# Attention and gated-FFN kernel on one core: another prologue for TensorE (products on ones, and the mixing weights in 16 chunks over 128 rows)

### What is the reference?

```python
h = gelu(embedding @ W0 + b0); h = gelu(h @ W1 + b1)
att = softmax(h @ W2 + b2)                           # 32 x 8
agg_w = einsum('bk,koi->boi', att, weight)           # 32 x 64 x 64: the mixing weights
y = einsum('boi,bih->boh', agg_w, x) + (att @ bias_k)[:, :, None]
q, k, v = (sign_with_mean_abs(bv) for bv in (bv_q, bv_k, bv_v))
attn = where(causal, sigmoid(4 * scale * (y*q) @ (y*k).T), 0)   # 4 heads of 256
x = x + attn @ (y*v)
c = grouped_conv(x, 9 taps, 4 groups) + c_weight @ cond + fside
gate = softmax over the 16 best of 64 experts of (c @ Wq.T) @ keys.T
x = x + ((c @ A.T) * gate) @ B.T * 2
```

### What was edited?

ones is filled first and has a semaphore of its own, so that the products on ones can start before the other constants are there. WARM goes from (6, 4) to (8, 5), and one product of 64 columns on ones follows each of the first two layers. The mixing weights are cut into 16 chunks of 256 columns instead of 4 of 1024: att16 has 16 chunks x 8 kernels = 128 rows, each form is made by four products of 256 columns instead of two of 512, and pack_m has 128 rows.

```diff
--- before.py
+++ after.py
@@ -51,16 +51,18 @@
 SCALING = 2.0
 LOWEST = -3.0e38
 FILL = (6, 4)
-WARM = (6, 4)
+WARM = (8, 5)
+NARROW = 64
 PIECES = 4
 ROUTER_AT = (1, 4)
-CH = 4
+CH, CS = 4, 4
 CW = S * S // CH
+SW = CW // CS
 
 
 
 PACK_P = {"emb_t": B, "w0": P, "w1": P, "w2": NK, "b0": 1, "b1": 1, "bq": 2 * H, "bk": 2 * H, "bv": 2 * H, "cw_t": S, "keys_t": E}
-PACK_M = {"wk_t": CW, "wk_n": CW, "b2": NK, "fside": S, "bias_k": S}
+PACK_M = {"wk_t": SW, "wk_n": SW, "b2": NK, "fside": S, "bias_k": S}
 
 
 def columns(pack):
@@ -93,7 +95,7 @@
 
         ident = sb("ident", [P, P])
         ones = sb("ones", [P, P])
-        chunk_mask = sb("chunk_mask", [CH * NK, CH])
+        chunk_mask = sb("chunk_mask", [P, CS * CH])
         mask_st = sb("mask_st", [P, S])
         mask_ts = sb("mask_ts", [P, S])
 
@@ -109,15 +111,15 @@
         qk = sb("qk", [P, 2 * H])
 
         pp = sb("pp", [P, sum(PACK_P.values())])
-        pm = sb("pm", [CH * NK, sum(PACK_M.values())])
+        pm = sb("pm", [P, sum(PACK_M.values())])
         cp, cm = columns(PACK_P), columns(PACK_M)
         bqkv = pp[:, cp["bq"].start:cp["bv"].stop].rearrange("p (a t) -> p a t", a=3)
         h0 = sb("h0", [P, B])
         h1 = sb("h1", [P, B])
         lg = sb("lg", [B, 4, NK])
         lgs = sb("lgs", [B, 4])
-        att_rep = sb("att_rep", [B, CH, NK])
-        att4 = sb("att4", [CH * NK, CH, B])
+        att_rep = sb("att_rep", [B, CH * CS, NK])
+        att16 = sb("att16", [P, CS * CH, B])
         bias_sb = sb("bias_sb", [B, 2, S])
         bqk_t = sb("bqk_t", [P, 4, 3, 2 * H])
         bqk_a = sb("bqk_a", [P, 3, H])
@@ -174,6 +176,7 @@
         toep_in = sem("toep_in")
         a_in = [sem(f"a_in{i}") for i in range(PIECES)]
         b_in = [sem(f"b_in{i}") for i in range(PIECES)]
+        ones_rdy = sem("ones_rdy")
         const_step = sem("const_step")
         consts = sem("consts")
         cond_mm = sem("cond_mm")
@@ -389,20 +392,23 @@
 
         @block.gpsimd
         def _(pool):
+            nc.gpsimd.memset(ones[:], 1.0).then_inc(ones_rdy, 1)
             nc.gpsimd.memset(ident[:], 0.0).then_inc(const_step, 1)
             nc.gpsimd.memset(chunk_mask[:], 1.0).then_inc(const_step, 1)
             nc.gpsimd.memset(mask_st[:], 0.5).then_inc(const_step, 1)
             nc.gpsimd.memset(mask_ts[:], 0.5).then_inc(const_step, 1)
-            nc.gpsimd.memset(ones[:], 1.0)
             pool.wait_ge(const_step, 4)
             nc.gpsimd.affine_select(out=ident[:], in_=ident[:], compare_op=ALU.not_equal, fill=1.0,
                                     base=0, pattern=[[-1, P]], channel_multiplier=1)
 
-            nc.gpsimd.affine_select(out=chunk_mask[:], in_=chunk_mask[:], compare_op=ALU.is_ge, fill=0.0,
-                                    base=0, pattern=[[-NK, CH]], channel_multiplier=1).then_inc(const_step, 1)
+            nc.gpsimd.affine_select(out=chunk_mask[:].rearrange("p (s c) -> p s c", s=CS),
+                                    in_=chunk_mask[:].rearrange("p (s c) -> p s c", s=CS), compare_op=ALU.is_ge, fill=0.0,
+                                    base=0, pattern=[[-NK, CS], [-NK * CS, CH]], channel_multiplier=1
+                                    ).then_inc(const_step, 1)
             pool.wait_ge(const_step, 5)
-            nc.gpsimd.affine_select(out=chunk_mask[:], in_=chunk_mask[:], compare_op=ALU.is_ge, fill=0.0,
-                                    base=NK - 1, pattern=[[NK, CH]], channel_multiplier=-1
+            nc.gpsimd.affine_select(out=chunk_mask[:].rearrange("p (s c) -> p s c", s=CS),
+                                    in_=chunk_mask[:].rearrange("p (s c) -> p s c", s=CS), compare_op=ALU.is_ge, fill=0.0,
+                                    base=NK - 1, pattern=[[NK, CS], [NK * CS, CH]], channel_multiplier=-1
                                     ).then_inc(const_step, 1)
             for j, lo in enumerate((0, S)):
                 rows = slice(lo, lo + S)
@@ -473,7 +479,7 @@
                 qs = slice(i * Q // PIECES, (i + 1) * Q // PIECES)
                 act.dma_start(a_raw[:, qs], a_t[:, qs]).then_inc(a_in[i], 16)
             act.dma_start(toep_sb[:], toep).then_inc(toep_in, 16)
-            act.wait_ge(const_step, 5)
+            act.wait_ge(ones_rdy, 1)
             nc.scalar.activation(th[:, 0, 0:1], ones[:, 0:1], ACT.Gelu)
 
             act.wait_ge(pp_in, 16)
@@ -589,7 +595,7 @@
             dve.wait_ge(pp_in, 16)
             dve.wait_ge(pm_in, 16)
             dve.wait_ge(cond_mm, 3)
-            nc.vector.tensor_tensor(lg[:, 0, :], ps_c[0][0:B, 0:NK], pm[:, cm["b2"]], ALU.add).then_inc(cond_dve, 1)
+            nc.vector.tensor_tensor(lg[:, 0, :], ps_c[0][0:B, 0:NK], pm[0:B, cm["b2"]], ALU.add).then_inc(cond_dve, 1)
             dve.wait_ge(cond_dve, 1)
             nc.vector.reduce_max(lgs[:, 0:1], lg[:, 0, :], AX.X).then_inc(cond_dve, 1)
             dve.wait_ge(cond_dve, 2)
@@ -597,18 +603,18 @@
             dve.wait_ge(cond_act, 3)
             nc.vector.reciprocal(lgs[:, 2:3], lgs[:, 1:2]).then_inc(cond_dve, 1)
             dve.wait_ge(cond_dve, 4)
-            nc.vector.tensor_scalar(att_rep[:], lg[:, 2:3, :].to_broadcast([B, CH, NK]),
+            nc.vector.tensor_scalar(att_rep[:], lg[:, 2:3, :].to_broadcast([B, CH * CS, NK]),
                                     lgs[:, 2:3], None, ALU.mult).then_inc(cond_dve, 1)
 
             dve.wait_ge(cond_mm, 4)
             dve.wait_ge(const_step, 10)
-            nc.vector.tensor_tensor(att4[:], ps_c[1][0:CH * NK, 0:B].unsqueeze(1).to_broadcast([CH * NK, CH, B]),
-                                    chunk_mask[:].unsqueeze(2).to_broadcast([CH * NK, CH, B]),
+            nc.vector.tensor_tensor(att16[:], ps_c[1][:, 0:B].unsqueeze(1).to_broadcast([P, CS * CH, B]),
+                                    chunk_mask[:].unsqueeze(2).to_broadcast([P, CS * CH, B]),
                                     ALU.mult).then_inc(cond_dve, 1)
             dve.wait_ge(cond_mm, 6)
             dve.wait_ge(bind_mm, 1)
             nc.vector.tensor_copy(bias_sb[:, 0, :], ps_s[0:B, 0:S]).then_inc(cond_dve, 1)
-            nc.vector.tensor_tensor(bias_sb[:, 1, :], ps_s[0:B, S:2 * S], pm[:, cm["fside"]],
+            nc.vector.tensor_tensor(bias_sb[:, 1, :], ps_s[0:B, S:2 * S], pm[0:B, cm["fside"]],
                                     ALU.add).then_inc(cond_dve, 1)
 
             nc.vector.reduce_sum(bqk_a[:], ps_s[:, 2 * S:2 * S + 6 * H].rearrange("p (a h j) -> p a h j", a=3, j=2),
@@ -845,42 +851,46 @@
 
         @block.tensor
         def _(pe):
-            def keep_busy(products):
+            def keep_busy(products, width=P):
 
 
                 for _ in range(products):
-                    nc.tensor.matmul(ps_t[:, 0:P], ones[:], ones[:], start=True, stop=True)
+                    nc.tensor.matmul(ps_t[:, 0:width], ones[:], ones[:, 0:width], start=True, stop=True)
 
             emb = pp[:, cp["emb_t"]]
-            pe.wait_ge(const_step, 5)
+            pe.wait_ge(ones_rdy, 1)
             keep_busy(WARM[0])
             pe.wait_ge(pp_in, 16)
             nc.tensor.matmul(ps_y[0][:, 0:B], pp[:, cp["w0"]], emb, start=True, stop=True).then_inc(cond_mm, 1)
+            keep_busy(1, NARROW)
             pe.wait_ge(cond_act, 1)
             nc.tensor.matmul(ps_y[1][:, 0:B], pp[:, cp["w1"]], h0[:], start=True, stop=True).then_inc(cond_mm, 1)
+            keep_busy(1, NARROW)
             pe.wait_ge(cond_act, 2)
             nc.tensor.matmul(ps_c[0][0:B, 0:NK], h1[:], pp[:, cp["w2"]], start=True, stop=True).then_inc(cond_mm, 1)
             keep_busy(WARM[1])
             pe.wait_ge(cond_dve, 5)
             pe.wait_ge(const_step, 6)
-            nc.tensor.matmul(ps_c[1][0:CH * NK, 0:B], att_rep[:].rearrange("b c k -> b (c k)"),
+            nc.tensor.matmul(ps_c[1][:, 0:B], att_rep[:].rearrange("b c k -> b (c k)"),
                              ident[0:B, 0:B], start=True, stop=True).then_inc(cond_mm, 1)
 
             pe.wait_ge(pm_in, 16)
-            pe.wait_ge(const_step, 10)
             pe.wait_ge(qk_abs, 1)
             nc.tensor.matmul(ps_s[:, 2 * S:2 * S + 6 * H], ones[:], bqk_t[:, 0].rearrange("p a t -> p (a t)"),
                              start=True, stop=True).then_inc(bind_mm, 1)
             pe.wait_ge(cond_dve, 6)
-            nc.tensor.matmul(ps_s[0:B, 0:S], att4[0:NK, 0, :], pm[0:NK, cm["bias_k"]],
+            nc.tensor.matmul(ps_s[0:B, 0:S], att16[0:NK, 0, :], pm[0:NK, cm["bias_k"]],
                              start=True, stop=True).then_inc(cond_mm, 1)
             nc.tensor.matmul(ps_s[0:B, S:2 * S], emb, pp[:, cp["cw_t"]], start=True, stop=True).then_inc(cond_mm, 1)
 
             for form, bank in (("wk_t", ps_z), ("wk_n", ps_c)):
                 for j in range(2):
-                    at = cm[form].start + j * 512
-                    nc.tensor.matmul(bank[j][:], att4[:].rearrange("r c b -> r (c b)"),
-                                     pm[:, at:at + 512], start=True, stop=True).then_inc(cond_mm, 1)
+                    for s in range(2):
```

(9 more changed lines are left out.)

### What did one profiled run look like?

How to read it: one execution, slowest core, us unless ns; L and a number is a source line. 1 busy time by engine, 2 the same in 40 slices (tenths; PEclk the granted TensorE clock), 3 DMA queues, 4 the chain that set the end, 5 groups by cost and what they waited for, 6 DMA issues and landing times.

```text
span 383.1 us, 7420 instructions
## 1 busy us (share of the span) xinstructions
PE 366.7 (96%) x2575; PEld 339.7 (89%) x2575; DVE 224.5 (59%) x591; ACT 90.2 (24%) x178; POOL 115.2 (30%) x89
## 2 busy tenths in 40 slices
PE   6978779999999999999999999999999999999996
PEld 5477779898999999898989999998989999998884
DVE  0467776555674837555665748475656647383542
ACT  4413422213040402222130403022131304030100
POOL 6044033242424041332424240422424241412010
PEclk9999889999999999999999999999999999999999
DMA  7565414151423315141514233241514142312302
GB/s 275 205 174 225 111 32 101 62 127 43 122 39 124 56 68 110 70 115 41 136 26 138 43 100 72 73 112 68 117 41 130 28 141 44 86 25 65 48 29 82
DMA packets 34766, 35.46 MB, mean 93 GB/s; under 512 B 8440, under 2 KB 27040, under 8 KB 34720
## 3 DMA queue, kind: packets, MB, share of 16 engines
q1 hardware_dynamic: 33408, 30.22, 30.2%
q10 hardware_dynamic: 1344, 5.06, 3.6%
HBM read 17.22 MB, written 9.46 MB: 70 GB/s over the span
## 4 chain that ended last, share of the span: by engine, by line
PE 84%; DVE 1%; ACT 0%; issue 0%; DVEq 0%
PE ps_c L945 14%; PE ps_z L963 8%; PE ps_z L995 8%; PE ps_z L1000 8%; PE ps_z L996 8%; PE ps_z L976 8%; PE ps_z L964 8%; PE ps_s L912 7%; PE ps_y L900 6%; PE ps_y L931 5%; PE ps_t L984 2%; PE ps_s L920 2%; PE ps_t L971 1%; PE ps_y L963 1%; PE ps_y L976 1%; PE ps_y L964 1%
## 5 line engine op out<-in xcount | busy, mean ns | idle before, releaser
L451 POOL TENSOR_TENSOR c_lo<-c_sb,c_hi 128x1024 fp32r<-128x1024 f32 x16 | 38.5, 2406 | 157.2 <-ACT c_hi L561 157.2
L963 PE MATMUL ps_z<-a_hi,c_hi 128*128 128x264 f32 x240 | 64.8, 302 | 2.7 <-ACT c_hi L561 2.7
L945 PE MATMUL ps_c<-toep_sb,xg 128*128 128x128 f32 x512 | 62.3, 275 | 0.0
L964 PE MATMUL ps_z<-a_lo,c_hi 128*128 128x264 f32 x240 | 61.2, 285 | 0.0
L945 PEld LDWEIGHTS ps_c<-toep_sb,xg 128*128 128x128 f32 x512 | 59.7, 192 | 0.0
L437 POOL TENSOR_TENSOR kT<-yT,qk 128x512 f32<-128x512 f32 x32 | 32.6, 1040 | 88.8 <-DVE yT L660 88.8
L794 DVE TENSOR_TENSOR o_sb<-ps_z,x_sb 128x512 f32<-128x512 f32 x32 | 22.1, 692 | 62.3 <-PE ps_z L1000 62.3
L995 PE MATMUL ps_z<-b_hi,zt_hi 128*128 128x512 f32 x128 | 51.0, 398 | 0.8 <-ACT zt_hi L554 0.8
L996 PE MATMUL ps_z<-b_lo,zt_hi 128*128 128x512 f32 x128 | 50.2, 392 | 0.0
L963 PEld LDWEIGHTS ps_z<-a_hi,c_hi 128*128 128x128 f32 x240 | 45.8, 191 | 2.9 <-issue 2.8
L964 PEld LDWEIGHTS ps_z<-a_lo,c_hi 128*128 128x128 f32 x240 | 45.9, 191 | 0.0
(11 more groups left out here) (134 smaller groups left out, 554.1 us busy)
## 6 DMA issues: line engine op xcount, KB each, us to landing
xg<-x_sb SPq DMA_DIRECT2D x128, 64.5 KB, 2.5
x_sb<-in_x SPq DMA_DIRECT2D x16, 512.0 KB, 3.5
out<-o_sb SPq DMA_DIRECT2D x32, 256.0 KB, 2.0
raw<-in_a_t ACTq DMA_DIRECT2D x4, 528.0 KB, 9.0
bias_bc<-bias_d SPq DMA_DIRECT2D x16, 128.0 KB, 2.9
raw<-in_b_t ACTq DMA_DIRECT2D x4, 512.0 KB, 7.2
toep_sb<-in_toep ACTq DMA_DIRECT2D x1, 512.0 KB, 10.6
agg_t<-c_sb SPq DMA_DIRECT2D x4, 128.0 KB, 3.7
```

The source lines that it names most:

```text
L451: nc.gpsimd.tensor_tensor(c_lo[:], c_sb[:], c_hi[:].bitcast(F32), ALU.subtract).then_inc(clo_rdy, 1)
L945: last = nc.tensor.matmul(ps_c[j][:, g * P:(g + 1) * P], xg[:, j, g, k:k + M], toep_sb[:, g, k, :], start=(k == 0), stop=(k == 1))
L963: nc.tensor.matmul(bank, c_hi[:, q, :], a_hi[:, q, cols], start=(q == 0), stop=False)
L964: nc.tensor.matmul(bank, c_hi[:, q, :], a_lo[:, q, cols], start=False, stop=False)
```

### How fast was the old version?

| what | value |
|---|---|
| time, median of 3 | 383.51 us (383.45 to 384.12) |
| the profiled execution | 384.97 us, span 383.1 us |
| TensorE matmul busy | 366.7 us, 96% of the span |
| VectorE, GpSimd, ScalarE busy | 59%, 30%, 24% |
| mean granted TensorE clock | 0.99 |

### What was predicted before the run?

TensorE, busy for nearly the whole span, was taken as the bound, so an earlier steady loop shortens the time. Gains of 1.0 + 1.1, about 2.1 us off 383.5, gave 381.4 us, between 379.2 and 383.7.

### Faster or slower?

Run time went down by 0.98%.

The changed kernel takes 380.16 us (median of 18 runs, 377.55 to 382.89), the kernel before 383.49 us beside it (18 runs, 382.74 to 385.95). The ratio is 0.9902, 95% interval 0.9878 to 0.9926: 1.0% faster, 3.3 us by the medians and 3.8 us by the ratio. The profiled execution took 380.59 us with a span of 378.7 us, 4.4 us less than the span before.

A forecast was written before the change was run, and what follows sets the result against it.

The forecast's parts named there:

- 128 rows raise the clock, and 32 do not: Prologue mixing products on TensorE: 128 rows deep, they reach full speed at about 14 us; the second form halves, giving 1.8 us.
- The step on VectorE: Prologue: VectorE waits for the second form before the low parts of A (3.57 us); about 1.0 us gained there.
- The wider masked multiply: Prologue, counted against the gain: 0.28 us before, estimated 0.7 us after; with other additions 0.4 to 1.0 us, 0.8 counted.
- vb caps the gain: First attention output waits for vb, whose arrival at 34.5 us moves by a microsecond at most.
- The residual (the attention output added to x) freed from GpSimd: Prologue: its halves take 3.45 us beside x_lo, 1.3 us alone; earlier x_lo separates them; half counted, 1.1 us.
- the gap ahead of the scores may drop the clock: TensorE's idle gap before the scores may lower the clock again, so only half the residual's gain was counted, 1.1 us.
- What the prologue is worth in all: Sum of the prologue's two gains, 1.0 + 1.1, about 2.1 us off 383.5 us.

### Why was the prediction right in time and direction, and wrong about where most of it comes from?

The prediction put 381.4 us between 379.2 and 383.7, with all of the gain, 2.1 us, in the prologue; 380.16 us were measured, ratio 0.9902 (0.9878 to 0.9926), a gain of 3.3 us by the medians and 3.8 us by the ratio. The prologue's part of that is 0.5 to 1.8 us by the estimates below. That the time lies so near the forecast is in part luck, as the loop added some 2.1 us for which the prediction had no term.

**The main cause was not foreseen: the loop.** Over half of the gain of 3.3 to 3.8 us, 2.13 us between the first pair's low part of the convolution (c_lo, on GpSimd) and the last in the two traces, comes from a loop whose pairs take 21.06 instead of 21.21 us. Its 512-column products start every 0.227 instead of 0.233 us; the 24 of a pair take 5.45 instead of 5.60 us, which is all of the difference. The change enlarges some tiles and shrinks pm (the packed mixing kernels), and by that moves zt, the stationary operand of these products, against b, the moving one, from 128 bytes above a multiple of 1024 to a multiple of 1024. With the tiles of the loop put back by an unused tile of 1040 columns, to 64 bytes above a multiple, the changed kernel kept only 1.2 us of its gain (ratio 0.9968, 0.9942 to 0.9995) and its pairs took 21.25 us. With an unused tile of 224 columns ahead of zt in the kernel before, which makes the distance a multiple of 1024, the 24 products took 5.48 us, pairs 21.10 us, and the ratio was 0.9927 (0.9902 to 0.9951) with no other part of the change. In all eleven kernels the 24 products took 5.59 to 5.60 us at 64 and 128 bytes above a multiple, and 5.45 or 5.48 us at one. The tiles beside b moved with it in every kernel; that b is the one that counts is argued from these products reading only b and zt. What the two reads do to each other was not measured, nor whether 1024 is the smallest such step, nor why one multiple gave 5.45 and another 5.48 us. The Trainium skill, "TensorE: Matmul & The Clock Gate", section "Step-by-step: what each phase is for", says that loading the next tile's weights takes no SBUF bandwidth from the running product, since the two have read ports of their own. The runs here show that the spacing of the products is not quite independent of where the two operands lie, by 0.006 us each; whether the weight load has a part in it, no run here shows.

**That 128 rows raise the clock, and 32 do not: right.** In all five profiled kernels with 128-row products the second form of the mixing weights took 1.89 to 3.05 us; in the six with 32 rows 3.62 us, half speed to the end. Cutting the 32-row products to the new width and number, with as many weight loads (eight records a form), left it at 3.62 us and the time at a ratio of 0.9994 (0.9975 to 1.0013), so it is the depth. In two of those six the clock then rose during the first y products, which have 128 rows and took 3.31 us instead of 3.75. More and earlier products on ones alone gave 1.0005 (0.9985 to 1.0025), and putting the old ones back into the changed kernel still gave 0.9914 (0.9891 to 0.9937). The Trainium skill has the clock start at 1.2 GHz and go to 2.4 GHz after sustained activity (same page, section "What's actually happening"); the traces agree for products that use all rows, and not for the mixing products of 32 rows, which ran back to back for seven microseconds in the kernel before and still took 3.62 us in their second form.

**The step on VectorE, 1.0 us gained by an earlier start of the low parts of A: it gave almost nothing in the profiled execution.** They started at 19.04 instead of 19.16 us. The wider masked multiply cost 0.69 instead of 0.28 us, as estimated, and the added products on ones delayed it; but the clock rose only late in the second form, which took 3.05 instead of 3.62 us, 0.57 us less where 1.8 us had been counted. With the old products on ones in the changed kernel, the second form took 1.89 us and the low parts started at 17.65 us, 1.5 us earlier than before. So the step's size hangs on when in these products the clock rises.

**That vb caps the gain: right.** The first attention output started at 34.46 instead of 34.53 us. With the old products on ones, the first pair was so early that VectorE waited 5.45 us for vb, and the output still started at 34.83 us.

**The residual (the attention output added to x) freed from GpSimd, 1.1 us: the mechanism is there, but that the change brought it is not shown.** It took 2.11 instead of 3.45 us in the profiled execution, 1.34 us less, as GpSimd's x_lo, the low part of x, started 1.49 us earlier, and 1.29 us where x_lo was over before it. But two kernels that still made their mixing weights from 32 rows (the one with narrower products and the one with 224 unused columns) had x_lo as early (35.02 and 34.89 us) and the residual as short (2.18 and 2.22 us), and two of the five with 128 rows had it at 3.30 and 3.46 us. The Trainium skill, "GPSIMD Engine Reference", section "Specifications", has GpSimd share its SBUF interfaces with VectorE and contend with VectorE instructions that have two SBUF inputs. The residual has two and agrees; the attention output, which reads one input from PSUM, takes 1.66 us with x_lo beside it and without.

**That the gap ahead of the scores may drop the clock: right.** In the changed kernel it did: the scores took 3.59 us behind a gap of 3.45 us, and the granted clock read 0.58 from 24 to 26 us. With the old products on ones in the changed kernel the gap was 2.38 us and the scores took 2.16 us. So part of what the early clock gives is lost again in some executions. That fits the measured spread of 377.55 to 382.89 us, wider than the 382.74 to 385.95 us before, but no run isolates it.

**What the prologue is worth in all, forecast at 2.1 us: likely less, and only roughly known.** 1.2 us (0.2 to 2.2) is what the changed kernel kept with its tiles put back, and as its loop was then 0.04 us a pair slower than before, some 0.6 us over 14 pairs, this gives an estimate of 1.8 us. Set against the kernel before with 224 unused columns, the changed kernel is lower by 0.0025 in the ratio, 1.0 us, of which its faster pairs (21.06 against 21.10 us) make some 0.5 us; this leaves an estimate of 0.5 us, and the two intervals overlap. One profile can't give it: the first c_lo starts anywhere from 51.3 to 53.4 us in kernels that have the old prologue, and from 51.2 to 53.1 us in those with the new one. In the three of the eleven profiled executions in which the granted clock stayed at 1.00 from 40 to 44 us it started at 51.2 to 51.4 us; the kernel before, with 0.75 and 0.50 there, is one of the late ones (53.29 us). Two of these three had the old prologue, so of the 2.11 us that lie ahead of the first c_lo in the two traces, part is likely the difference between two executions and not the change.

### What carries over to other kernels?

When a change alters the size of any tile, look at the time of one round of a loop that it doesn't touch: an unused tile of a few hundred bytes a partition ahead of an operand of a long product is a cheap experiment, and here it alone gave a ratio of 0.9927, with 1.6 us of its 2.8 us seen in the loop. If TensorE's clock is low ahead of real work, look at how many rows that work uses: here 128 rows instead of 32 raised it and a few more products on ones did not. Then look for gaps behind it that lose the clock again. A faster engine in a prologue pays only up to the next arrival that it does not control (here vb), so move that arrival too. And before a stretch of one profile is credited to a change, see how far the same stretch moves between kernels that don't have the change: here it was 2 us.

### What did the runs show of the hardware that was not expected?

- Products of 128 rows by 512 columns with new weights for each started every 0.233 us when zt_hi lay 64 or 128 bytes above a multiple of 1024 bytes from b_hi (seven kernels), and every 0.227 or 0.228 us at a multiple (four kernels). The 264-column products of a pair took 6.07 to 6.08 us in nine of these kernels, fast and slow ones, and 6.11 us in two.
- A shift of all tiles together by 32 bytes changes nothing (ratio 1.0001, 0.9982 to 1.0020).
- Products of 32 rows by 512 or 256 columns, 7.2 us of them back to back, did not raise TensorE's clock in any of six kernels: their second form took 3.62 us, against 1.89 to 3.05 us with 128 rows.
- The granted clock read 1.00 up to its first recorded fall also where products ran at half speed (the first y products, 3.75 us for what takes 1.95 us later).
